# Second layer of a low-rank feed-forward over seven tiles of 128 tokens instead of eight batches of 112

**Profiler page.** The page is one execution under the profiler, slowest core; times in us unless marked ns, Lnnn a source line. Parts: engine busy times, 40 slices in busy tenths (PEclk is TensorE's granted clock), DMA queues, the critical chain, the costliest instruction groups (busy, mean ns, idle before and its releaser), DMA issues.

```text
span 350.7 us, 8277 instructions
## 1 busy us (share of the span) xinstructions
PE 338.0 (96%) x3256; PEld 267.7 (76%) x3256; DVE 193.5 (55%) x623; ACT 145.4 (41%) x340; POOL 57.6 (16%) x95
## 2 busy tenths in 40 slices
PE   7889999999999999998999999999899999999996
PEld 6556767777777676776789889989688889798875
DVE  4576778867867686856711212123897677351500
ACT  2435545556465544463432211203446675332400
POOL 3200304010101010102200000215954211200000
DMA  8976160600001000062194999701100101101000
GB/s 225 330 208 231 15 228 10 234 15 3 15 2 45 2 16 2 16 236 80 32 296 131 324 336 324 194 22 52 54 14 4 52 7 54 56 27 53 28 26 26
DMA packets 24885, 35.30 MB, mean 101 GB/s; under 512 B 2608, under 2 KB 21408, under 8 KB 24736
## 3 DMA queue, kind: packets, MB, share of 16 engines
q1 hardware_dynamic: 22160, 31.73, 28.4%
q0 software_dynamic: 768, 1.84, 1.8%
q10 hardware_dynamic: 1920, 1.21, 1.3%
HBM read 31.06 MB, written 3.72 MB: 99 GB/s over the span
## 4 chain that ended last, share of the span: by engine, by line
PE 87%; DVE 5%; DMA 4%; issue 1%; ACT 1%; ACTq 0%; DVEq 0%
PE ps L669 8%; PE ps L814 8%; PE ps L679 8%; PE ps L504 7%; PE ps L792 7%; PE ps L454 6%; PE ps L546 6%; PE ps L525 5%; PE ps L426 4%; PE ps L568 3%; PE ps L745 3%; PE ps L616 2%; DMA w_in<-in_L_xattn_Wq 2%; PE ps L520 2%; PE ps L417 2%; PE ps L761 2%
## 5 line engine op out<-in xcount | busy, mean ns | idle before, releaser
L1389 POOL TENSOR_TENSOR rstd<-veps,neghalf 112x1 f32<-112x1 f32 x32 | 18.6, 581 | 147.1 <-DVE veps L1115 146.1
L932 ACT ACTIVATE heads<-ps 125x896 f32<-125x896 f32 x34 | 29.3, 915 | 13.8 <-PE ps L525 13.8
L669 PEld LDWEIGHTS ps<-xT,ring 128*128 128x128 f32 x256 | 29.8, 192 | 1.1 <-ACT xT L885 0.7
L669 PE MATMUL ps<-xT,ring 128*128 128x112 f32 x256 | 29.9, 275 | 0.4 <-ACT xT L885 0.4
L1159 DVE TENSOR_REDUCE mneg<-ps 112x2 f32<-112x750 f32 x32 | 29.7, 927 | 0.0
L814 PE MATMUL ps<-heads,ring 128*112 128x256 f32 x128 | 28.8, 382 | 0.0
L679 PE MATMUL ps<-ring,heads 128*112 128x256 f32 x128 | 28.8, 379 | 0.0
L504 PE MATMUL ps<-heads 32*112 32x375 f32 (+2 forms) x384 | 27.0, 391 | 0.0
L814 PEld LDWEIGHTS ps<-heads,ring 128*112 128x112 f32 x128 | 22.3, 177 | 6.1 <-issue 1.4
L454 PE MATMUL ps<-w_in,ctxT 128*125 128x256 f32 x96 | 25.8, 393 | 0.0
L525 PE MATMUL ps<-heads 32*125 32x224 f32 x384 | 25.6, 354 | 0.0
(11 more groups left out here) (153 smaller groups left out, 581.4 us busy)
## 6 DMA issues: line engine op xcount, KB each, us to landing
ring<-in_L_ffn_W SPq DMA_DIRECT2D x16, 1024.0 KB, 6.6
ctxT<-in_ctxT SPq DMA_DIRECT2D x8, 375.0 KB, 11.7
heads<-in_L_ffn_W SPq DMA_DIRECT2D x2, 1024.0 KB, 9.9
ring<-x_by_odd_rows_dram SPq DMA_DIRECT2D x4, 448.0 KB, 3.6
ring<-in_mask SPq DMA_DIRECT2D x1, 1312.5 KB, 7.1
expert_in_dram<-eo SPq DMA_DIRECT2D x1, 896.0 KB, 11.1
b2row<-in_L_ffn_b SPq DMA_DIRECT2D x8, 112.0 KB, 7.6
out_dram<-ring SPq DMA_DIRECT2D x8, 112.0 KB, 1.9
```

The source lines that it names most:

```text
L669: mm = pe.matmul(o[:, f * S:(f + 1) * S], w1e[e % RING][:, k, ft * P:(ft + 1) * P], xT[:, k, e * S:(e + 1) * S], start=k == 0, stop=k == D ...
L932: act.activation(weights(b, step)[0:KC, js.start:js.stop, :], o[0:KC, :, 0:2 * QW], ACT.Exp, scale=DK ** -0.5).then_inc(free, 1)
```

**Old kernel.**

- time, median of 3 runs: 353.69 us (351.81 to 353.79)
- profiled execution: 352.48 us, span 350.7 us
- granted TensorE clock: 1.0
- TensorE (PE) busy: 338.0 us, 96%
- VectorE (DVE) busy: 193.5 us, 55%
- ScalarE (ACT) busy: 145.4 us, 41%
- GpSimd (POOL) busy: 57.6 us, 16%
- chain that ended last: PE 87%, DVE 5%, DMA 4%

**Reference program.**

```python
def _L1_ffn_ref(x, W1, b1, W2, b2, scale):          # H = 1024, D = 256
    lt = dynamic_slice(x, 1, 16, axis=1)
    even, odd = lt[:, ::2, :], lt[:, 1::2, :]
    m1 = (even[:, :4, :, None] * odd[:, :4, None, :]).reshape(Bx, Hx, Dx)
    m2 = (even[:, 4:, :, None] * odd[:, 4:, None, :]).reshape(Bx, Dx, Hx)
    h = einsum('bsd,hd->bsh', x, W1) + scale * einsum('bsd,bhd->bsh', x, m1) + b1
    h = gelu(h)
    return einsum('bsh,oh->bso', h, W2) + scale * einsum('bsh,boh->bso', h, m2) + b2
...
x = x + _L1_ffn_ref(_layernorm(x), W1, b1, W2, b2, scale)
```

**Patch.** The 896 tokens of the eight batches are cut into seven tiles of 128, so that a tile t holds tokens of the batches t and t + 1. `tiles_behind(p)` names the tiles whose second layer runs behind pair p: tile 0, then two for each pair. The hidden units `gT` and the low-rank coefficients `vT` are kept for all tokens instead of two pairs. `evenq` has one matrix for each tile with the even rows of both its batches, and `half_rows` zeroes the coefficients that belong to the other batch of a pair. The residual moves from `xres` (a batch in 112 partitions) to `rest` (a tile in 128 partitions) by one or two transfers a batch, on SyncE, behind the broadcast of the pair; the output is added in `rest` and stored from there, all stores behind the last pair's transfers.

```diff
@@ -89,6 +89,8 @@
 FFN_AT = 9
 NPAIR = NB // 2
 FFN_STEPS = FFN_AT + 8
+
+NTILES = T // P
 QS = 4
 OQ = D // QS
 
@@ -97,6 +99,21 @@
 
     j = i - FFN_AT
     return {0: 0, 1: 1, 3: 2, 5: 3}.get(j)
+
+
+def tile_pieces(b):
+
+    first = b * S
+    cut = min(S, (first // P + 1) * P - first)
+    pieces = [(0, cut, first // P, first % P)]
+    if cut < S:
+        pieces.append((cut, S, first // P + 1, 0))
+    return pieces
+
+
+def tiles_behind(p):
+
+    return (0,) if p == 0 else (2 * p - 1, 2 * p)
 
 
 def second_of(i):
@@ -244,8 +261,13 @@
         w2f = cut(heads, FT * D).rearrange("p (f o) -> p f o", f=FT)
         hid = [cut(heads, FT * S).rearrange("p (f s) -> p f s", f=FT) for _ in range(2)]
 
-
-        evenq = cut(heads, NB * D).rearrange("p (b o) -> p b o", b=NB)
+        rest = heads[:, at[0] - 2 * FT * S:at[0]].rearrange("p (t o) -> p t o", t=NTILES)
+
+
+        vT = heads[:, 0:T]
+
+
+        evenq = cut(heads, NTILES * D).rearrange("p (t o) -> p t o", t=NTILES)
         odd2 = cut(heads, 2 * DT * 32).rearrange("p (n k j) -> p n k j", n=2, k=DT)
         wv_at1 = w_in[:, 0]
 
@@ -299,14 +321,11 @@
         pr = [cut(late, S2) for _ in range(2)]
         pT1 = [cut(late, NKC * S).rearrange("p (c s) -> p c s", c=NKC) for _ in range(2)]
         sm1 = cut(late, 4 * NB).rearrange("p (b j) -> p b j", j=4)
-        gT = [cut(late, FT * 2 * S).rearrange("p (f s) -> p f s", f=FT) for _ in range(2)]
-
-
-        vT = [cut(late, 2 * S) for _ in range(2)]
+        gT = cut(late, FT * T).rearrange("p (f s) -> p f s", f=FT)
         evp = [cut(late, D) for _ in range(2)]
         uT = [cut(late, S) for _ in range(2)]
         ubc = [cut(late, 4 * 2 * S).rearrange("p (j s) -> p j s", j=4) for _ in range(2)]
-        outs = [cut(late, D) for _ in range(2)]
+        half_rows = sb("half_rows", [P, 2])
         scale_t = sb("scale_t", [P, 1])
 
         ps = ctx.enter_context(nc.psum_tensor("ps", [P, 8, 512], F32))
@@ -377,7 +396,9 @@
         ld_even = [sem(f"even_rows_loaded{b}") for b in range(NB)]
         pre_ready = sem("first_layer_sums_ready")
         gelu_ready = sem("gelu_ready")
-        stored = [sem(f"out_stored{n}") for n in range(2)]
+        half_rows_ready = sem("half_rows_ready")
+        ld_rest = [sem(f"residual_by_tiles{b}") for b in range(NB)]
+        stored = sem("out_stored")
         dve = sem("dve_step")
         acts = sem("act_step")
         pools = sem("pool_step")
@@ -802,24 +823,22 @@
                 o = open_bank(("LV", p), n)
                 for k in range(DT):
                     for q in range(QS):
-                        mm = pe.matmul(o[32 * q:32 * q + 32, 0:2 * S], odd2[:, s, k, :], gT[s][:, DT * q + k, :],
+                        mm = pe.matmul(o[32 * q:32 * q + 32, 0:2 * S], odd2[:, s, k, :], gT[:, DT * q + k, 2 * p * S:2 * (p + 1) * S],
                                        start=k == 0, stop=k == DT - 1, skip_group_check=True)
                 mm.then_inc(filled[n], 1)
 
-            def second_layer(b):
-                p, x = divmod(b, 2)
-                n = 4 + x
-                o = open_bank(("F2", b), n)
+            def second_layer(t):
+                n = 4 if t == 0 else 5 - t % 2
+                o = open_bank(("F2", t), n)
                 for ft in range(FT):
-                    pe.matmul(o[0:S, 0:D], gT[p % 2][:, ft, x * S:(x + 1) * S], w2f[:, ft, :],
-                              start=ft == 0, stop=False)
-
-            def second_low_rank(b):
-                p, x = divmod(b, 2)
-                read(("LV", p))
-                pe.wait_ge(ld_even[b], 64)
-                n = place["F2", b][0]
-                pe.matmul(bank(n)[0:S, 0:D], vT[p % 2][:, x * S:(x + 1) * S], evenq[:, b, :],
+                    pe.matmul(o[:, 0:D], gT[:, ft, t * P:(t + 1) * P], w2f[:, ft, :], start=ft == 0, stop=False)
+
+            def second_low_rank(t):
+                read(("LV", (t + 1) // 2))
+                for b in (t, t + 1):
+                    pe.wait_ge(ld_even[b], 64)
+                n = place["F2", t][0]
+                pe.matmul(bank(n)[:, 0:D], vT[:, t * P:(t + 1) * P], evenq[:, t, :],
                           start=False, stop=True).then_inc(filled[n], 1)
 
             for i in range(FFN_STEPS):
@@ -838,15 +857,14 @@
                     p = second_of(i)
                     by_odd_of_hidden(p)
                     if p < NPAIR - 1:
-                        second_layer(2 * p)
-                        second_layer(2 * p + 1)
-                        second_low_rank(2 * p)
-                        second_low_rank(2 * p + 1)
+                        for t in tiles_behind(p):
+                            second_layer(t)
+                        for t in tiles_behind(p):
+                            second_low_rank(t)
                     else:
-                        second_layer(2 * p)
-                        second_low_rank(2 * p)
-                        second_layer(2 * p + 1)
-                        second_low_rank(2 * p + 1)
+                        for t in tiles_behind(p):
+                            second_layer(t)
+                            second_low_rank(t)
                 if i - 4 == NB - 1:
                     attend(5, NB - 1)
 
@@ -1056,14 +1074,19 @@
                 for ft in range(FT):
                     if ft % 2 == 0:
                         act.wait_ge(pre_ready, 4 * p + ft // 2 + 1)
-                    act.activation(gT[p % 2][:, ft, :], gT[p % 2][:, ft, :], ACT.Gelu, bias=fb1col[:, ft:ft + 1])\
+                    pair = gT[:, ft, 2 * p * S:2 * (p + 1) * S]
+                    act.activation(pair, pair, ACT.Gelu, bias=fb1col[:, ft:ft + 1])\
                        .then_inc(gelu_ready, 1)
 
             def place_v(p):
+                if p == 0:
+                    act.wait_ge(half_rows_ready, 1)
                 o, free = full(("LV", p))
-                if p >= 2:
-                    act.wait_ge(*filled_at(("F2", 2 * p - 3)))
-                act.activation(vT[p % 2][:, :], o[:, 0:2 * S], ACT.Copy).then_inc(free, 1)
+                for x in range(2):
+                    ins = act.activation(vT[:, (2 * p + x) * S:(2 * p + x + 1) * S], o[:, x * S:(x + 1) * S], ACT.Copy,
+                                         scale=half_rows[:, x:x + 1])
+                ins.then_inc(free, 1)
+
 
             o, free = full("WQK")
             act.activation(wqk[:, :, :], o[:, 0:DT * D].rearrange("p (k e) -> p k e", k=DT), ACT.Copy)\
@@ -1262,6 +1285,11 @@
             v.memset(evenq[:, :, :], 0.0).then_inc(zeros_ready, 1)
             v.memset(odd2[:, :, :, :], 0.0).then_inc(zeros_ready, 1)
 
+            for x in range(2):
+                rows = ident[:, :].rearrange("p (q r) -> p q r", q=QS)[:, :, 4 * x:4 * x + 4]
+                ins = v.tensor_reduce(half_rows[:, x:x + 1], rows, AX.XY, ALU.add)
+            ins.then_inc(half_rows_ready, 1)
+
             def finish(e):
                 o, free = full(("DN", e))
                 v.wait_ge(ld_b2[e % 2], 16 * (e // 2 + 1))
@@ -1317,8 +1345,6 @@
             def add_rank_one_to_sums(p):
 
                 s = p % 2
-                if p >= 2:
-                    v.wait_ge(*filled_at(("F2", 2 * p - 3)))
                 v.wait_ge(ld_u[s], 16 * (p // 2 + 1))
                 for n in range(4):
                     o, free = full(("F1", p, n))
@@ -1326,7 +1352,7 @@
                         for x in range(2):
 
                             even = (2 * p + x) * S + 1 + 2 * n
-                            ins = v.scalar_tensor_tensor(gT[s][:, 2 * n + f, x * S:(x + 1) * S],
+                            ins = v.scalar_tensor_tensor(gT[:, 2 * n + f, (2 * p + x) * S:(2 * p + x + 1) * S],
                                                          ubc[s][:, n, x * S:(x + 1) * S], xT[:, f, even:even + 1],
                                                          o[:, (2 * f + x) * S:(2 * f + x + 1) * S], ALU.mult, ALU.add)
                     ins.then_inc(free, 1)
@@ -1345,12 +1371,11 @@
                 v.tensor_scalar(odd2[:, p % 2, :, 4 * x:4 * x + 4], xT[:, :, b * S + 10:b * S + 18:2], scale_t[:, :],
                                 None, ALU.mult).then_inc(odd_ready, 1)
 
-            def finish_ffn(b):
-                o, free = full(("F2", b))
-                v.wait_ge(xb2_ready, b + 1)
-                if b >= 2:
-                    v.wait_ge(stored[b % 2], 16 * (b // 2))
-                v.tensor_tensor(outs[b % 2][0:S, :], o[0:S, 0:D], xres[:, b, :], ALU.add).then_inc(free, 1)
+            def finish_ffn(t):
+                o, free = full(("F2", t))
+                for b in (t, t + 1):
+                    v.wait_ge(ld_rest[b], 16 * len(tile_pieces(b)))
+                v.tensor_tensor(rest[:, t, :], o[:, 0:D], rest[:, t, :], ALU.add).then_inc(free, 1)
 
             combine(0)
             for i in range(FFN_STEPS):
@@ -1370,8 +1395,8 @@
                         odd_rows(b)
                     add_rank_one_to_sums(first_of(i))
                 if second_of(i) is not None:
```

(43 more changed lines are left out.)

**Estimate beforehand.** TensorE was taken to bound the kernel, its chain of waits from 300.7 us to the end being almost all matmuls. The sum was 353.69 - 3.98 + 0.3 = 350.0 us, range 349.0 to 352.4.

**After the run.** Faster: a run takes 0.75% less time than it did.

The changed kernel took 349.63 us, the median of 14 runs (348.19 to 352.03). The kernel before, run beside it 14 times, took 352.44 us (351.81 to 357.70). The ratio is 0.9925, with a 95% interval of 0.9898 to 0.9952: 0.75% faster, about 2.6 to 2.8 us, where 350.0 us and 1.04% had been forecast. The slowest run of the kernel before, 357.70 us, does not enter the ratio. The profiled execution took 350.12 us, its span was 348.2 us, and its mean granted clock 0.995 instead of 1.0. TensorE was busy for 335.7 us, 2.3 us less than before, with 3238 matmul records instead of 3256.

What follows compares the result with a forecast made beforehand.

Steps and rivals of the forecast that it cites:

- one unit of the second layer less: Behind the first pair, one tile computed instead of two batches takes 3.98 us off TensorE's chain.
- A unit costs the same with 128 stationary tokens as with 112: TensorE's second layer: each matmul streams 256 output columns either way, so a tile takes the same time as a batch.
- The lateness of VectorE's additions: Second pair: broadcast some 1.5 us later behind residual transfers, slack 0.38 us, additions 1.1 us late, up to 2.
- The catching up: VectorE's idle time ahead of the three later groups of additions, 1.3 us in all, makes up lateness.
- the 0.3 us of the sum: Lateness left after VectorE catches up, reaching TensorE through the next normalisation: 0 to 0.7 us, taken as 0.3 us.
- a gain of over 1%: Whole kernel faster by over 1%: chance 0.50, against 0.41 for within 1%.
- The slower outcome that the forecast named: SyncE's two-tile even-row transfers issue twice as long, two stalls of about 4 us, 358 us; slower by over 1%: 0.09.

**Why the forecast held, and which of its terms did not.**

**The main cause of the gain is one unit of the second layer less: 3.88 us on TensorE's chain.** The step behind the first pair, from the second layer's first matmul to the transposes behind it, took 7.96 us before and 4.08 us after. With the second layer of one tile computed twice, which makes eight units again, the kernel took 353.19 us and the ratio to the kernel before was 1.0006 (0.9971 to 1.0040). With eight of its matmuls left out of the old kernel, and nothing else changed, the kernel took 349.38 us and the ratio was 0.9903 (0.9873 to 0.9932). So the gain is the count of units; the waits for buffers that went away with it add nothing that shows within these intervals. The forecast had 3.98 us for this term, half of the two units' time. That was 0.10 us too much: the second of two units takes less of the chain than the first, 3.45 against 3.65 us for its sixteen records.

**A unit costs the same with 128 stationary tokens as with 112.** The forecast said so because each matmul streams 256 columns either way. The sixteen records of the last unit but one took 3.64 us on the chain before and 3.65 us after. The record of a weight load grew from 177 to 190 ns, but both are below the 224 ns between matmul records (7.16 us for 32), and the pace did not change. The Trainium skill's page "TensorE: Matmul & The Clock Gate", section "Back-to-back issue gap", gives N / 2.4 + 2.5 ns for the gap of an isolated matmul at full clock, with N the moving columns, and says that in a stream the weight loads help to set the spacing. By that formula 256 columns would be an estimate of 109 ns; for these float32 records the measured 224 ns decides.

**The lateness of VectorE's additions came out right because two errors cancelled.** The forecast held that three residual transfers ahead in SyncE's queue send the second pair's broadcast out 1.5 us late, that a slack of 0.38 us takes part of it up, and that VectorE's first addition is 1.1 us late; it was 1.13 us. But the broadcast went out only 1.11 us late, though the three transfers held the queue for 1.90 us: the queue does not run without a pause, as the forecast had it, and its wait behind the next write to DRAM shrank from 2.83 to 2.00 us, issue included. And the broadcast landed 4.0 us after its issue instead of 3.7 us, which used up the slack. With the residual transfers moved out of the way in the changed kernel it landed after 3.6 us again, so the longer flight goes with the residual transfers issued behind it. They also account for most of the late issue: added alone to the old kernel they made the broadcast 0.81 us and the additions 0.94 us late; without them the changed kernel's broadcast still went out 0.25 us late, from even-row transfers that write two tiles.

**The catching up was sized wrong.** The forecast let VectorE make up 1.3 us, the whole idle time between its four groups of additions, which would have left nothing of 1.1 us; the 0.3 us of the sum was picked inside a range of 0 to 0.7 us. VectorE makes up only 0.86 us: closed up, four groups take 4.66 us and at TensorE's pace 5.52 us, as a gap of about 0.14 us stays between groups. So 0.27 us was left over. That it is close to the 0.3 us of the sum is partly luck. With the residual transfers alone in the old kernel nearly nothing was left, 0.08 us.

**A second cost of the same size was missed: VectorE stood idle 0.35 us longer ahead of the normalisation that TensorE waits for.** The gap was 0.50 us instead of 0.15 us, and no semaphore ended it. The old kernel with only the change's two small reductions, which run at 175 us, showed the same 0.50 us near 300 us; the changed kernel with the reductions moved behind that place showed 0.15 us. In the old kernel the same delay of about 0.35 us falls on a semaphore instruction that stands two places behind the normalisation in VectorE's program, and is hidden there while the normalisation runs. So the delay belongs to a place in VectorE's program, and two more instructions ahead of it brought the normalisation onto that place. What happens at that place is open. Both costs together are 0.62 to 0.63 us of the step: 8.57 us after against 7.94 us before, from the start of the first layer to the transposes.

**The clock of one execution was left out.** In the profiled execution of the changed kernel the granted clock was 0.66 between 162.7 and 167.7 us, where the kernel before had 1.00; TensorE ran at the lower of its two levels, 1.2 GHz, for part of it, and four matmuls took 2.05 instead of 1.12 us. At the step of the change that execution was 0.92 us behind for it, in code that the change did not touch. It is not the change's doing: of 33 runs of the old kernel 16 had a mean clock of 1.0, of 14 of the changed kernel 7. The runs at full clock alone have medians of 352.02 and 348.88 us, 3.14 us apart though not taken side by side, where the traces without the dip give 3.88 - 0.62 = 3.26 us. The two profiles add up as well: 0.92 + 0.62 - 3.88 + 0.04 behind the step - 0.21 in the last store is -2.51 us, and the spans differ by 2.5 us.

**The time forecast was closer than its difference.** Forecast were 350.0 us and a gain of 3.7 us; measured were 349.63 us and a gain of 2.8 us from medians, 0.75% by the ratio. The forecast started from a median of 353.69 us over three runs. Fourteen runs of the same kernel have 352.44 us. The error of 1.25 us in the start is larger than the 0.9 us by which the gain fell short, and of the opposite sign, so the time is nearly right partly by luck. It also put a gain of over 1% a little ahead of one within 1%, and the smaller one came. The slower outcome that the forecast named, transfers into two tiles that take twice as long to issue, did not come about: with the residual transfers out of the way, the two sets of four ahead of the broadcast took 2.55 and 2.16 us, and before the change 2.43 and 2.03 us.

**What to carry to other kernels.**

Where the moving side sets a matmul's time, count the units: repacking 8 x 112 stationary rows as 7 x 128 saves one whole unit, and only in the step that has one unit less. A transfer put into an engine's queue is to be costed by what is behind it in that queue, and by the waits that are already there, which can take up part of it. What then comes late is caught up only by the difference between the consumer's closed-up pace and its supplier's: here additions that start 1.13 us late cost 0.27 us. And a difference of under 1% needs the granted clock of every run beside the times, as a dip of the clock elsewhere was a third as large as the gain.

**What was not expected of the hardware.**

- A delay of 0.35 us belongs to a place in VectorE's program and not to one instruction. In the four kernels that have the two reductions 125 us ahead of it, it falls on the normalisation (idle for 0.50 instead of 0.15 us); in the four that do not, on the semaphore instruction two places further on (0.4 instead of 0.1 us behind the normalisation's start). The Trainium skill's page "Runtime: NRT & Kernel Launch", section "Instruction fetch mechanics", says that an engine's instruction memory is refilled in blocks of 256 instructions, and that crossing a boundary is mostly hidden. That the delay is such a boundary fits, but no run here shows it.
- The granted clock fell for some microseconds at different places, without a difference in the program before them: to 0.66 at 162.7 to 167.7 us in the changed kernel, and to 0.66 at 240 to 245 us in the old kernel with the two reductions added and in the old kernel with eight matmuls left out. The three matmul groups ahead of the first place had each waited 0.38 to 0.66 us for another engine, in the execution without a dip as well.
- Three transfers within the chip took 1.90 us of SyncE's queue to issue (0.63 us each), and the broadcast with others issued behind it landed 4.0 us after its issue instead of 3.6 us (medians of four).
